# A graph-attention kernel: layer 1's VectorE order changed, each projection rounded and subtracted in halves of 384 columns

## The diff under test

On VectorE, in layer 1, the three last `e_low` stood in one block ahead of the four `evacuate(t, 2)`, each of which was followed by a `diagonal(t)`. Now `e_low` and `evacuate` alternate, two evacuations stand ahead of `e_low(3)`, and the four `diagonal` follow at the end. In both layers `round_proj` and `proj_low` handle n = 0 and n = 1 of a tile in an instruction of 384 columns each, where one instruction took 768; the semaphores count eight events in a step where they counted four, and `evacuate` and `attend` wait for the counts that go with it.

```diff
--- before.py
+++ after.py
@@ -45,6 +45,7 @@
     off_at = [0, 3 * P]
 
 
+    EIGHT = (8, 8, 8, 8)
     FOUR = (4, 4, 4, 4)
     THREE = (3, 3, 3, 3)
     TWO = (2, 2, 2, 2)
@@ -353,7 +354,7 @@
                     lo, hi = i * P, (i + 1) * P
                     for m, j in enumerate(j for j in range(TILES) if j != i):
                         if i == 0:
-                            pe.wait_ge(hw_lo_done, at(it, s, j + 1, FOUR))
+                            pe.wait_ge(hw_lo_done, at(it, s, 2 * j + 2, EIGHT))
                         n = int(j < i)
                         products(dst, [(et_hi[:, j, lo:hi], et_lo[:, j, lo:hi],
                                         hw_hi[:, j, n, :], hw_lo[:, j, n, :])], first=m == 0, last=False)
@@ -462,8 +463,9 @@
                     act.activation(m_rows, bank(it, s, "M")[:, :], ACT.Copy).then_inc(m_copied, 1)
 
                 def round_proj(t):
-                    act.wait_ge(p_freed, at(it, s, p_count(t, 1), N_P))
-                    act.activation(hw_hi[:, t, :, 0:dim], proj[:, t % 2, :, :], ACT.Copy).then_inc(hw_hi_done, 1)
+                    for n in range(2):
+                        act.wait_ge(p_freed, at(it, s, p_count(t, n), N_P))
+                        act.activation(hw_hi[:, t, n, 0:dim], proj[:, t % 2, n, :], ACT.Copy).then_inc(hw_hi_done, 1)
 
                 def round_e(i):
                     act.wait_ge(masked, at(it, s, i + 1, FOUR))
@@ -639,8 +641,8 @@
                             dve.wait_ge(z_done, at(it, s, 0, N_Z))
                         dst = hs[:, t, 0:dim]
                     else:
-                        if n == 0 and t >= 2:
-                            dve.wait_ge(hw_lo_done, at(it, s, t - 1, FOUR))
+                        if t >= 2:
+                            dve.wait_ge(hw_lo_done, at(it, s, 2 * t + (n - 3), EIGHT))
                         dst = proj[:, t % 2, n, :]
                     dve.tensor_tensor(dst, bank(it, s, "P", t, n)[:, 0:dim], bias[:, layer, n, :],
                                       ALU.add).then_inc(p_freed, 1)
@@ -764,12 +766,18 @@
                 if early:
                     x_shift_of(2)
                 if layer == 1:
-                    for t in range(1, TILES):
-                        e_low(t)
-                for t in range(TILES):
-                    evacuate(t, 2)
-                    if layer == 1:
+                    e_low(1)
+                    evacuate(0, 2)
+                    e_low(2)
+                    evacuate(1, 2)
+                    evacuate(2, 2)
+                    e_low(3)
+                    evacuate(3, 2)
+                    for t in range(TILES):
                         diagonal(t)
+                else:
+                    for t in range(TILES):
+                        evacuate(t, 2)
                 if not final:
                     for db in range(KB):
                         h_low(db)
@@ -863,9 +871,10 @@
                     pool.memset(hs[:, :, dim:EXT], 1.0).then_inc(ones_done, 1)
 
                 def proj_low(t):
-                    pool.wait_ge(hw_hi_done, at(it, s, t + 1, FOUR))
-                    pool.tensor_tensor(hw_lo[:, t, :, 0:dim], proj[:, t % 2, :, :], hw_hi[:, t, :, 0:dim].bitcast(F32),
-                                       ALU.subtract).then_inc(hw_lo_done, 1)
+                    for n in range(2):
+                        pool.wait_ge(hw_hi_done, at(it, s, 2 * t + (n + 1), EIGHT))
+                        pool.tensor_tensor(hw_lo[:, t, n, 0:dim], proj[:, t % 2, n, :],
+                                           hw_hi[:, t, n, 0:dim].bitcast(F32), ALU.subtract).then_inc(hw_lo_done, 1)
 
                 def triangles(i):
                     if i >= 2:
```

## The program it belongs to

```python
h = jnp.maximum(_layernorm(x), 0.0)                       # x: (16, 512, 384) f32
def layer(h, params):                                     # twice, wl, ws, wr: 384 x 384
    u = jnp.einsum('bid,bjd->bij', h, h) / temper
    a = softmax(u)
    delta = a * adjacency_matrix
    attn = delta / (jnp.sum(delta, -1, keepdims=True) + 1e-10)
    hl, hs, hr = h @ wl.T + b_l, h @ ws.T + b_s, h @ wr.T + b_r
    ctx = (attn * upper) @ hl + diagonal(attn)[..., None] * hs + (attn * lower) @ hr
    o = (ctx - mean(ctx)) / jnp.sqrt(var(ctx) + 1e-12) * g + beta
    return relu(o)
out = x + layer(layer(h))
```

## The kernel as it stood

| what | before |
|---|---|
| median of 3 runs (range) | 1245.35 us (1244.75 to 1246.8) |
| profiled execution: its own time, its span | 1246.26 us, 1244.5 us |
| TensorE matmul busy (PE) | 1214.1 us, 98% |
| VectorE busy (DVE) | 910.9 us, 73% |
| ScalarE busy (ACT) | 500.3 us, 40% |
| GpSimd busy (POOL) | 501.2 us, 40% |
| granted TensorE clock, mean | 0.997 |

### One profiled run, no edit

One profiled execution on the slowest core, in us unless ns is written; L12 is line 12 of the kernel. 1 busy time (PEld: TensorE's weight loads), 2 busy tenths in 40 slices (PEclk: granted clock), 3 DMA queues, 4 the chain that ended last, 5 costly groups with the idle time before them and its releaser, 6 DMA issues.

```text
span 1244.5 us, 18469 instructions
## 1 busy us (share of the span) xinstructions
PE 1214.1 (98%) x7146; PEld 1184.0 (95%) x7146; DVE 910.9 (73%) x2046; ACT 500.3 (40%) x933; POOL 501.2 (40%) x486
## 2 busy tenths in 40 slices
PE   8999999999999999999999999999999999999996
PEld 7999999999999999999999999999999999999995
DVE  5567985589855898548985599755897568965688
ACT  4445433345333443333443434435243443334431
POOL 3464333444433444334443244442444334444334
PEclk9999999999999999999999999999999999999998
DMA  8001220013100131001310023100221003110000
GB/s 296 20 20 53 92 77 1 1 60 98 64 1 1 60 110 51 1 1 60 110 52 1 1 70 101 52 1 1 88 82 52 1 8 103 66 45 1 1 26 26
DMA packets 37000, 60.83 MB, mean 49 GB/s; under 512 B 2352, under 2 KB 27952, under 8 KB 36912
## 3 DMA queue, kind: packets, MB, share of 16 engines
q1 hardware_dynamic: 36624, 59.26, 14.5%
q10 hardware_dynamic: 288, 0.39, 0.1%
HBM read 47.06 MB, written 12.58 MB: 48 GB/s over the span
## 4 chain that ended last, share of the span: by engine, by line
PE 64%; DVE 24%; ACT 5%; issue 4%; DMA 3%; POOL 0%; POOLq 0%; DVEq 0%
PE u_ps L270 11%; PE u_ps L272 11%; PE u_ps L271 11%; PE rot_ps L271 9%; PE rot_ps L270 9%; PE rot_ps L272 9%; DVE et_lo L617 5%; DVE e_sb L612 3%; DMA x_norm<-x_dram 3%; DVE proj L645 3%; DVE u_ps L624 3%; PE rot_ps L336 2%; ACT x_norm L489 1%; DVE x_stats L554 1%; DVE hs L645 1%
## 5 line engine op out<-in xcount | busy, mean ns | idle before, releaser
L270 PE MATMUL rot_ps<-w_hi,ht_hi 128*128 128x384 f32 x1152 | 392.5, 341 | 0.2 <-DVE proj L645 0.2
L271 PE MATMUL rot_ps<-w_lo,ht_hi 128*128 128x384 f32 x1152 | 388.2, 337 | 0.0
L272 PE MATMUL rot_ps<-w_hi,ht_lo 128*128 128x384 f32 x1152 | 388.0, 337 | 0.0
L867 POOL TENSOR_TENSOR hw_lo<-proj,hw_hi 128x768 fp32r<-128x768 f32 x128 | 223.5, 1746 | 406.0 <-ACT hw_hi L466 406.0
L270 PEld LDWEIGHTS rot_ps<-w_hi,ht_hi 128*128 128x128 f32 x1152 | 216.3, 188 | 0.5 <-DVE proj L645 0.5
L271 PEld LDWEIGHTS rot_ps<-w_lo,ht_hi 128*128 128x128 f32 x1152 | 216.4, 188 | 0.0
L272 PEld LDWEIGHTS rot_ps<-w_hi,ht_lo 128*128 128x128 f32 x1152 | 216.0, 187 | 0.0
L645 DVE TENSOR_TENSOR proj<-rot_ps,bias 128x384 f32<-128x384 f32 x256 | 138.2, 548 | 53.0 <-PE rot_ps L272 52.9
L440 ACT ACTIVATE u_off<-u_ps 128x384 f32<-128x384 f32 x64 | 28.1, 439 | 367.8 <-PE u_ps L272 367.8
L879 POOL TENSOR_TENSOR dg<-et_hi,tri 128x256 fp32r<-128x256 f32 x128 | 107.0, 836 | 128.3 <-PE u_ps L272 128.3
L466 ACT ACTIVATE hw_hi<-proj 128x768 fp32r<-128x768 f32 x128 | 108.0, 844 | 115.7 <-DVE proj L645 115.7
(11 more groups left out here) (88 smaller groups left out, 2030.5 us busy)
## 6 DMA issues: line engine op xcount, KB each, us to landing
out_dram<-z SPq DMA_DIRECT2D x64, 192.0 KB, 2.0
x_norm<-x_dram SPq DMA_DIRECT2D x15, 768.0 KB, 4.5
adj_a<-adj_t_dram SPq DMA_DIRECT2D x8, 1024.0 KB, 5.2
adj_b<-adj_t_dram SPq DMA_DIRECT2D x8, 1024.0 KB, 5.4
x_a<-x_dram SPq DMA_DIRECT2D x8, 768.0 KB, 4.6
x_b<-x_dram SPq DMA_DIRECT2D x8, 768.0 KB, 5.0
w_stage<-w_t_dram SPq DMA_DIRECT2D x4, 576.0 KB, 5.6
e_sb<-w_t_dram SPq DMA_DIRECT2D x1, 576.0 KB, 5.5
```

What stands on the lines that cost most here:

```text
L270: pe.matmul(dst, a_hi, b_hi, start=first and m == 0, stop=False)
L271: pe.matmul(dst, a_hi, b_lo, start=False, stop=False)
L272: done = pe.matmul(dst, a_lo, b_hi, start=False, stop=last and m == n - 1)
L867: pool.tensor_tensor(hw_lo[:, t, :, 0:dim], proj[:, t % 2, :, :], hw_hi[:, t, :, 0:dim].bitcast(F32), ALU.subtract).then_inc(hw_lo_done, 1)
```

## On the chip

Change in run time: -1.7%.

The changed kernel takes 1224.42 us (median; 1223.43 to 1224.8) against 1245.55 us before (both now of four runs): 0.9828 of the time, 95% interval 0.9811 to 0.9845, or 21.1 us less. Its profiled execution took 1223.43 us with a span of 1221.7 us.

A forecast was written before the change was run, and what follows sets the result against it. The prediction took TensorE to bound the kernel, busy for 98% of the span. Eight steps losing 1.40 us and seven losing 1.26 us made 20.0 us at most; counting 18 gave 1227 us, range 1222 to 1236.

The forecast's parts named there:

- the 12.0 us that the waits show: Layer 1: transposes wait 12.0 us in 15 places for the bank that an evacuation of hs frees.
- each kind of step: Layer 1, steps with transposes: s = 2 loses 1.40 us, eight times; s = 3 loses 1.26 us, seven times.
- 18 of the 20 us: Layer 1 transposes: 20.0 us at most to win back over both kinds of step, of which 18 were counted.
- the price of a later last subtraction: VectorE, layer 1: e_low(3), for which the first attention product waits, gets three evacuations in front; no size of its own.
- The case for slower: Layer 1: e_low(3) late, each attention phase starts 0.3 us later, 5 us in 16 steps, 1250 us; chance of slower 0.04.

## Review

### Why the prediction was right

The main cause: the change let VectorE finish layer 1's work in time for TensorE, which had waited for it in the transposes, and so took off 21.1 us (1245.55 to 1224.42 us). VectorE was late for two reasons. Its subtractions of the score parts stood still while GpSimd's 768-column subtraction of the projections ran, and small diagonal instructions stood between evacuations that the transposes needed. The halves shorten the first, the new order removes the second. From the transposes of the row maxima to the first attention product, the steps of layer 1 are 21.6 us shorter in all, of 22.8 us between the two profiled spans, so that nearly the whole gain lies where this says.

- The prediction said that TensorE bounds the kernel and loses about 20 us around the transposes of layer 1, more than the 12.0 us that the waits show, because the second and third transposes are held up too. That was right. In one pair, TensorE took 15.80 and 15.54 us from the transposes of the row maxima to the first attention product in the two steps of layer 1 (558.50 to 574.30, 597.94 to 613.48), and 14.25 and 14.15 us after (550.19 to 564.44, 587.84 to 601.99).
- The size was somewhat low: 1.40 and 1.26 us for each kind of step, against 1.55 and 1.39 us in that pair. In each step 0.08 us of the difference are the time from the first transpose to the attention when nothing holds it: the prediction took 1.31 us for it from a step of layer 0, and after the change it is 1.23 us. The other 0.07 and 0.05 us were lost ahead of the first transpose, beyond the wait that the profile lists. Then only 18 of the 20 us were counted, so that 1227 us was forecast where 1224.42 us came.
- The prediction held that evacuations moved ahead of two of the three score subtractions would do most of it, and that the halves only pay the price of a later last subtraction. Here the weights were wrong. With the new order alone the kernel took 1233.15 us, with the halves alone 1232.91 us: 12.5 and 12.7 us less, and together 21.1 us. With GpSimd's subtraction replaced by a write of zeros, the old order took 1222.49 us. And with nothing moved but the diagonals, which the prediction does not name, it took 1232.33 us; with the halves and the diagonals alone moved, 1225.31 us. So of the new order the diagonals' place does nearly all the work. That the time came out in spite of the wrong shares is in part luck: both parts were in the change.
- The two gains sum to more than 21.1 us because they are for the most part the same microseconds. Ahead of the attention products of layer 1 the new order alone gave back 20.8 us and the halves alone 12.8 us, of 21.6 us with both. What the halves add to the new order is about the 8.2 us that it lost again further on. Little is left after that: the chain of work that ended last is 96% TensorE (64% before), and the lowest time of any run, with the write of zeros, is about 2 us below the changed kernel's.
- The prediction did not see that VectorE's lateness is carried from one step to the next. With the new order alone the transposes no longer waited, but VectorE ended the first of a pair's two layer 1 steps late, the load of x_norm was issued 1.30 us later against the transposes than in the changed kernel, and TensorE waited in the next step for the row maxima, 7.7 us in seven pairs.
- It took VectorE to wait until a GpSimd subtraction is over, from one score subtraction of 2.16 us that ended 0.55 us after it, and expected halves to save up to 0.8 us a time. They saved 1.0 us there (1.15 us), and the longest of all fell from 2193 to 1286 ns. The Trainium skill, page "SBUF — State Buffer", section "Who interferes with whom", says that a VectorE instruction with two SBUF inputs contends with a GpSimd instruction that reads SBUF, and not with one that only writes it. The traces agree on both: beside the subtraction 2.16 us, beside the write of zeros 0.68 us.
- The case for slower said that more and shorter GpSimd instructions would meet more of the score subtractions. They did: the median of these rose from 681 to 1034 ns. But the mean fell from 1119 to 947 ns, and in one step the last of them was ready 0.98 us before TensorE started the product that needs it (563.46 and 564.44).
- That layer 0 had no wait to give back (outside the stretch named above the spans differ by only 1.2 us), and that two instructions in place of one cost little, was right: ScalarE's busy time rose by 14.5 us and GpSimd's by 36.7 us, at 42% and 44% of the span.

What stays open: rounding in halves on ScalarE, and moving the score subtractions among the evacuations, are each worth at most about 1.5 us beside the rest (1225.90 and 1225.31 us without them), and the intervals do not tell that from nothing.

### What to carry to other kernels

When a VectorE instruction takes two inputs from SBUF while GpSimd reads there too, compare the longest with the median of VectorE's instruction before moving anything: 2193 against 681 ns meant that it stood behind the other engine, and cutting GpSimd's instruction in two was worth as much as a new order. Read a wait together with the stretch behind it up to the next piece of work, since a chain of small holds can cost as much as the wait that is listed. A cure at one place can show the lateness again at the next: look at the stretch behind it too. And two cures of one lateness do not add up: once the chain of work is nearly all TensorE, the second is worth only what is left.

### What the runs showed of the hardware

- The hold goes both ways, and instructions alternate. With the new order alone a GpSimd subtraction that began just before an e_low of 0.67 us took 2.26 us in place of 1.70 us:

```profile
564.88 2.26 POOL L873 TENSOR_TENSOR hw_lo<-proj,hw_hi 128x768 fp32r<-128x768 f32 x1 [1.98 <-ACT hw_hi L466]
...
564.91 0.67 DVE L617 TENSOR_TENSOR et_lo<-e_sb,et_hi 128x512 fp32r<-128x512 f32 x1
```

  And with halves in the changed kernel two of them took 2.29 us in place of 1.85 us, with an e_low between.
- A VectorE instruction with one input in SBUF and one in PSUM was not held. Before the change an evacuation inside a GpSimd subtraction took 0.55 us, as much as its mean over all 256 (548 ns):

```profile
562.51 1.70 POOL L867 TENSOR_TENSOR hw_lo<-proj,hw_hi 128x768 fp32r<-128x768 f32 x1 [4.21 <-ACT hw_hi L466]
...
563.24 0.55 DVE L645 TENSOR_TENSOR proj<-rot_ps,bias 128x384 f32<-128x384 f32 x1
```

- The small diagonal instructions, which also read two tensors of SBUF, are held too. In the changed kernel they stand beside GpSimd's triangle products of 0.78 us:

```profile
564.01 0.78 POOL L888 TENSOR_TENSOR dg<-et_hi,tri 128x256 fp32r<-128x256 f32 x1
...
564.13 0.80 DVE L631 SCALAR_TENSOR_TENSOR diag_junk<-e_sb,ident 128x128 f32<-128x128 f32 x1
...
565.62 0.28 DVE L631 SCALAR_TENSOR_TENSOR diag_junk<-e_sb,ident 128x128 f32<-128x128 f32 x1
```

  One that meets a product takes 0.80 us, one that meets none 0.28 us. Their median rose from 334 to 810 ns with the change, at a place where TensorE does not wait for them.
- Halving costs GpSimd more than nothing: 128 subtractions of 768 columns were 223.5 us, 256 of 384 columns 260.9 us, holds by VectorE among them.
